# A block-quantised FFN stage: products with the block inverses on GpSimd, the residual through TensorE and ScalarE, and another order of work

### What is the reference?

```python
def fp4_quant_dequant(x):                      # blocks of 16 along the last dim
    xb = x.reshape(shape[:-1] + (shape[-1] // 16, 16))
    scale = jnp.maximum(jnp.max(jnp.abs(xb), axis=-1, keepdims=True) / 6.0, 1e-12)
    idx = jnp.searchsorted(_MID, jnp.abs(xb / scale))
    return (_GRID[idx] * jnp.sign(xb) * scale).reshape(shape)

def fp4_linear(x, w):
    return jnp.einsum('bsk,nk->bsn', fp4_quant_dequant(x), fp4_quant_dequant(w))

gate, y = fp4_linear(x, w_gate), fp4_linear(x, w_up)
out = fp4_linear(silu(gate) * y, w_down)
# used as: x = x + ffn(layernorm(x))
```

### What was edited?

In both four-bit stages the product of x or h with the block inverses moves from VectorE to GpSimd. x is added to the down product in PSUM by a product with the identity on TensorE, and ScalarE copies the sum over x, in place of VectorE's add. VectorE takes all maxima and inverses first, then rounds x of the next pair, takes statistics, and rounds h of both samples one after the other. TensorE does gate/up of the next pair's sample 0 ahead of the turn of h of sample 0. Both stages are written out for all 16 pairs, with absolute semaphore counts.

```diff
@@ -792,12 +788,21 @@
         y = [y_bank[:, u * 2 * C:(u + 1) * 2 * C] for u in range(2)]
         normed, quantised, xT_ps, xT_sb, added = (sem(n) for n in ("normed", "quantised", "xT_ps", "xT_sb", "added"))
         gu_ps, silu, gated, h_ready, hT_ps, hT_sb, y_ps = (
-            pair(n) for n in ("gu_ps", "silu", "gated", "h_ready", "hT_ps", "hT_sb", "y_ps"))
-        t_ok, u_ok = sem("t_ok"), sem("u_ok")
+            sem(n) for n in ("gu_ps", "silu", "gated", "h_ready", "hT_ps", "hT_sb", "y_ps"))
+        inv_ok, t_ok, u_ok = sem("inv_ok"), sem("t_ok"), sem("u_ok")
         left_in, back_in = pair("left_in"), pair("back_in")
-
-        chain_0, chain_h = Chain(sem("chain_0"), 6), Chain(sem("chain_h"), 2 + 3 * 6)
+        chain = Chain(sem("chain"), 0)
         block = ctx.enter_context(nc.Block())
+
+        blocks = lambda t: t[:, :, :, :].rearrange("p u h (b i) -> p (u h b) i", i=BLK)
+        x_stream = (blocks(xn), blocks(xa), blocks(xu), x_max[:, :], x_inv[:, :], blocks(xq))
+        h_stream = [(h[:, u], ha[:, u], hu[:, u], h_max[:, u], h_inv[:, u], hq[:, u]) for u in range(2)]
+
+        def nth_x(k):
+            return 3 * k - 2 if k else 0
+
+        def nth_h(k, u):
+            return 3 * k + 2 + u if k < n_k - 1 else 3 * k + 1 + u
 
         if scratch is not None:
 
...
@@ -813,28 +818,63 @@
                     sp.dma_start(core.x[:, pair_of, :, :],
                                  scratch[pair_of].rearrange("b (h p) c -> p b h c", h=2)).then_inc(back_in[k % 2], 16)
 
+        @block.gpsimd
+        def _(pool):
+
+            def scale(stream, nth):
+                t, inv = stream[0], stream[4]
+                reach(pool, inv_ok, nth + 1)
+                pool.tensor_tensor(t, t, inv[:, :, None].broadcast_to(t.shape), ALU.mult).then_inc(t_ok, 1)
+
+            scale(x_stream, nth_x(0))
+            for k in range(n_k):
+                if k + 1 < n_k:
+                    scale(x_stream, nth_x(k + 1))
+                for u in range(2):
+                    scale(h_stream[u], nth_h(k, u))
+
         @block.vector
         def _(dve):
-            prime(dve, [quantised, added, t_ok], gated, h_ready)
-            blocks = lambda t: t[:, :, :, :].rearrange("p u h (b i) -> p (u h b) i", i=BLK)
-
-            x_stream = (blocks(xn), blocks(xa), blocks(xu), x_max[:, :], x_inv[:, :], blocks(xq))
-            h_stream = [(h[:, u], ha[:, u], hu[:, u], h_max[:, u], h_inv[:, u], hq[:, u]) for u in range(2)]
 
             def gate_times_up(k, u):
-                dve.wait_ge(silu[u], done(k + 1))
-                chain_h.link(dve, dve.tensor_tensor(h[:, u].rearrange("p b i -> p (b i)").rearrange(
-                    "p (h f) -> p h f", h=2), sg[:, u], up, ALU.mult))
-                dve.sem_inc(gated[u], 1)
-
-            def finish(k):
-
-                dve.wait_ge(y_ps[1], done(k + 1))
-                both = core.x[:, bass.ds(k * 2, 2), :, :]
-                dve.tensor_tensor(both, both, y_bank.rearrange("p (u h c) -> p u h c", u=2, h=2),
-                                  ALU.add).then_inc(added, 1)
+                reach(dve, silu, 2 * k + u + 1)
+                reach(dve, hT_ps, 2 * (k - 1) + u + 1)
+                dve.tensor_tensor(h[:, u].rearrange("p b i -> p (b i)").rearrange("p (h f) -> p h f", h=2), sg[:, u],
+                                  up, ALU.mult).then_inc(gated, 1)
+
+            def block_maxima(stream):
+                return chain.mark(dve.tensor_reduce(stream[3], stream[0], AX, ALU.max, apply_absolute_value=True))
+
+            def inverses(streams, marks):
+                for i, (t, a, u, amax, inv, out) in enumerate(streams):
+                    chain.wait(dve, marks[i])
+                    marks[i] = chain.mark(dve.tensor_scalar(amax, amax, 1.0 / 6.0, 1e-12, ALU.mult, ALU.max))
+                for i, (t, a, u, amax, inv, out) in enumerate(streams):
+                    chain.wait(dve, marks[i])
+                    marks[i] = chain.mark(dve.reciprocal(inv, amax))
+                for i, (t, a, u, amax, inv, out) in enumerate(streams):
+                    chain.wait(dve, marks[i])
+                    dve.tensor_scalar(inv, inv, NUDGE, None, ALU.mult).then_inc(inv_ok, 1)
+
+            def round_to_grid(stream, nth):
+                t, a, u, amax, inv, out = stream
+                reach(dve, u_ok, nth + 1)
+                chain.link(dve, dve.scalar_tensor_tensor(out=t, in0=a, scalar=1.5, in1=u, op0=ALU.max, op1=ALU.add))
+                chain.link(dve, dve.scalar_tensor_tensor(out=t, in0=a, scalar=1.5, in1=t, op0=ALU.max,
+                                                         op1=ALU.subtract))
+                return dve.scalar_tensor_tensor(out=out, in0=t, scalar=-1.0 / SHRINK, in1=amax[:, :, None].broadcast_to(
+                    t.shape), op0=ALU.mult, op1=ALU.mult)
+
+            def round_x(k):
+                reach(dve, xT_ps, k)
+                round_to_grid(x_stream, nth_x(k)).then_inc(quantised, 1)
+
+            def round_h(k, u):
+                round_to_grid(h_stream[u], nth_h(k, u)).then_inc(h_ready, 1)
+
+            def stats(k):
                 if scratch is None:
-                    dve.wait_ge(added, done(k + 1))
+                    dve.wait_ge(added, k + 1)
                     core.take_stats(dve, k)
                 elif k >= LAG:
                     returned(k - LAG)
@@ -844,147 +884,149 @@
                 dve.wait_ge(back_in[k % 2], 16 * (k // 2 + 1))
                 core.take_stats(dve, k)
 
-            def step(k, first, left):
-                chain_h.body(k)
+            reach(dve, normed, 1)
+            inverses([x_stream], [block_maxima(x_stream)])
+            round_x(0)
+            for k in range(n_k):
                 gate_times_up(k, 0)
-                dve.wait_ge(hT_ps[0], done(k))
-                if left:
-                    dve.wait_ge(normed, done(k + 2))
-                    dve.wait_ge(xT_ps, done(k + 1))
-                    last = quantise(dve, chain_h, [x_stream, h_stream[0]], t_ok,
-                                    lambda i: dve.wait_ge(u_ok, done(3 * k + i + 2)), lambda: gate_times_up(k, 1))
-                    last[0].then_inc(quantised, 1)
-                    last[1].then_inc(h_ready[0], 1)
-                else:
-                    quantise(dve, chain_h, h_stream[:1], t_ok, lambda i: dve.wait_ge(u_ok, done(3 * k + 2)),
-                             lambda: gate_times_up(k, 1))[0].then_inc(h_ready[0], 1)
-                dve.wait_ge(hT_ps[1], done(k))
-                quantise(dve, chain_h, h_stream[1:], t_ok,
-                         lambda i: dve.wait_ge(u_ok, done(3 * k + (4 if left else 3))),
-                         None if first else lambda: finish(k - 1))[0].then_inc(h_ready[1], 1)
-
-            dve.wait_ge(normed, done(1))
-            quantise(dve, chain_0, [x_stream], t_ok, lambda i: dve.wait_ge(u_ok, done(1)))[0].then_inc(quantised, 1)
-            if scratch is None:
-                pipelined(dve, n_k, step)
-            else:
-                for k in range(n_k):
-                    step(k, k == 0, min(2, n_k - 1 - k))
-            finish(n_k - 1)
+                now, marks = [], []
+                if k + 1 < n_k:
+                    reach(dve, normed, k + 2)
+                    now.append(x_stream)
+                    marks.append(block_maxima(x_stream))
+                reach(dve, gated, 2 * k + 1)
+                now.append(h_stream[0])
+                marks.append(block_maxima(h_stream[0]))
+                inverses(now, marks)
+                gate_times_up(k, 1)
+                reach(dve, gated, 2 * k + 2)
+                inverses(h_stream[1:], [block_maxima(h_stream[1])])
+                if k + 1 < n_k:
+                    round_x(k + 1)
+                if k:
+                    stats(k - 1)
+                round_h(k, 0)
+                round_h(k, 1)
+            stats(n_k - 1)
...
         @block.scalar
         def _(act):
-            prime(act, [normed, xT_sb, u_ok], silu, hT_sb)
-
-            def shrink(stream, t, a, u):
-
-                act.wait_ge(t_ok, done(stream))
-                act.activation(u, t, ACT.Copy, scale=SHRINK)
-                act.activation(a, t, ACT.Abs).then_inc(u_ok, 1)
+
+            def shrink(stream, nth):
+                reach(act, t_ok, nth + 1)
+                act.activation(stream[2], stream[0], ACT.Copy, scale=SHRINK)
+                act.activation(stream[1], stream[0], ACT.Abs).then_inc(u_ok, 1)
 
             def norm(k):
-
+                reach(act, quantised, k)
                 for u in range(2):
                     last = core.normalise_on(act, xn[:, u], k * 2 + u)
                 last.then_inc(normed, 1)
 
             def copy_x(k):
-                act.wait_ge(xT_ps, done(k + 1))
-                act.wait_ge(gu_ps[1], done(k))
+                reach(act, xT_ps, k + 1)
+                reach(act, gu_ps, 2 * k)
```

(101 more changed lines are left out.)

### Where does the old version spend its time?

The page is one execution under the profiler, slowest core; times in us unless marked ns, Lnnn a source line. Parts: engine busy times, 40 slices in busy tenths (PEclk is TensorE's granted clock), DMA queues, the critical chain, the costliest instruction groups (busy, mean ns, idle before and its releaser), DMA issues. The chain is left out here.

```text
span 2180.0 us, 41023 instructions
## 1 busy us (share of the span) xinstructions
PE 1734.6 (80%) x15249; PEld 1180.9 (54%) x15249; DVE 1483.8 (68%) x3124; ACT 1063.7 (49%) x1831; POOL 162.9 (7%) x246
## 2 busy tenths in 40 slices
PE   3899995666666888666666699887968999999788
PEld 2444443544554666445555455446745777766566
DVE  7455554899994888689999433457734777777655
ACT  1788885555544222145554100225843555555377
POOL 2000000000002333200000011530000000000000
PEclk9999997888887999878888799998968999999989
DMA  5000000000000000000010200880000000000001
GB/s 191 2 2 2 2 2 1 0 0 0 0 0 1 1 1 1 1 10 29 31 32 29 92 0 0 283 268 1 0 0 1 2 2 2 2 2 2 1 29 48
DMA packets 60196, 58.63 MB, mean 27 GB/s; under 512 B 1936, under 2 KB 59536, under 8 KB 59664
## 3 DMA queue, kind: packets, MB, share of 16 engines
q1 hardware_dynamic: 60048, 56.56, 8.1%
HBM read 47.77 MB, written 8.78 MB: 26 GB/s over the span
## 5 line engine op out<-in xcount | busy, mean ns | idle before, releaser
L634 ACT ACTIVATE spike_w<-banks 128x1024 f32<-128x1024 f32 x256 | 244.7, 1025 | 44.5 <-PE banks L669 43.4
L942 PE MATMUL banks<-weights,fp_xq 128*128 128x128 f32 x128 | 35.7, 433 | 188.5 <-DVE fp_xq L762 188.5
L1706 DVE TENSOR_REDUCE gqa_nmx<-banks 128x2 f32<-128x256 f32 x128 | 54.4, 425 | 149.7 <-PE banks L1895 149.7
L1786 ACT ACTIVATE gqa_pr<-banks 128x768 f32<-128x768 f32 x128 | 103.9, 811 | 93.4 <-PE banks L1906 88.6
L683 PE MATMUL banks<-spike_w,spike_vp 128*32 128x256 f32 x2048 | 137.9, 387 | 3.1 <-ACT spike_w L634 1.4
L950 PE MATMUL banks<-wguT,fp_xqT 128*128 128x352 f32 x256 | 126.9, 585 | 7.3 <-DVEq L828 3.8
L1346 PE MATMUL banks<-taps_w,hyena_xnT 128*128 128x384 f32 x384 | 131.1, 492 | 0.0
L1537 DVE SCALAR_TENSOR_TENSOR ternary_hl<-banks,ternary_hr 128x512 fp32r<-128x512 f32 x128 | 86.2, 691 | 64.2 <-ACT ternary_hr L1576 64.1
L942 PEld LDWEIGHTS banks<-weights,fp_xq 128*128 128x128 f32 x128 | 22.9, 216 | 195.5 <-DVE fp_xq L762 195.5
L1720 DVE RECIPROCAL gqa_total<-gqa_total 128x128 f32<-128x128 f32 x128 | 119.9, 941 | 7.7 <-ACT gqa_total L1792 7.7
L151 DVE BATCH_NORM_STATS2 st<-x 128x6 f32<-128x128 f32 (+1 forms) x512 | 110.0, 280 | 6.9 <-DMA x<-scratch 3.6
(11 more groups left out here) (257 smaller groups left out, 4398.8 us busy)
## 6 DMA issues: line engine op xcount, KB each, us to landing
hyena_toep<-filters SPq DMA_DIRECT2D x64, 512.0 KB, 8.8
x<-in_x SPq DMA_DIRECT2D x4, 1024.0 KB, 14.5
scratch<-x SPq DMA_DIRECT2D x16, 256.0 KB, 2.1
x<-scratch SPq DMA_DIRECT2D x16, 256.0 KB, 2.8
out<-x SPq DMA_DIRECT2D x16, 256.0 KB, 2.3
raw_weights<-in_wr SPq DMA_DIRECT2D x1, 2400.0 KB, 17.3
raw_weights<-in_wr SPq DMA_DIRECT2D x1, 1187.5 KB, 12.1
weights<-in_wf SPq DMA_DIRECT2D x1, 1096.5 KB, 7.1
```

Source lines behind the costliest of these rows:

```text
L634: act.activation(w[:, u % RING, 2 * half:2 * half + 2, :, :].rearrange("p g m n -> p (g m n)"), banks_of(u, half).rearrange("p a n -> p (a ...
L1786: act.activation(pr[:, n % 2, u], Y2, ACT.Exp).then_inc(expd, 1)
```

### What were the times without the change?

| | value |
|---|---|
| profiled execution / its span | 2181.93 us / 2180.0 us |
| first four-bit stage | about 370 to 655 us of the span |
| second four-bit stage | about 925 to 1226 us |
| 370 to 655 us: VectorE, TensorE, ScalarE, GpSimd busy | 256.67, 187.31, 140.42, 0.00 us |
| 425 to 625 us: VectorE busy, granted TensorE clock | 182.15 of 200 us, 0.82 |
| VectorE, one operation on 128x704 / 128x512 | 0.88 to 0.89 / 0.69 us |
| VectorE, the three small ones on 128x44 (L738, L739, L740) | 0.186, 0.401, 0.186 us |
| ScalarE: one shrink pass 128x704 (L885, L886) | 0.784, 0.775 us |
| ScalarE: SiLU (L902), x copy (L897), h copies (L907, L908) | 0.740, 0.600, 0.598 + 0.370 us |
| GpSimd in the window stage: TENSOR_TENSOR 128x512 (L1040) | 1.493 us |

### What did the forecast say?

A longer loop through TensorE was to bound the kernel: 17.4 us at full clock, 1 to 2 more for the lowered clock, so 18.4 to 19 a pair against 18.09, 16 us slower: 2198 us, 8 times in 10 within 2158 to 2245.

### Did it help?

New time over old: 1.0315, so slower.

The changed kernel takes 2251.26 us (median of 4 runs, 2250.69 to 2256.69) against 2183.65 us for the kernel before on the same chip: 67.6 us more, ratio 1.0315 (95% interval 1.0302 to 1.0328), so it is slower. Its profiled execution has a span of 2248.9 us.

A forecast was written before the change was run, and what follows sets the result against it.

The forecast's parts named there:

- 3.15 us a pair: VectorE, per pair of samples: two products 128x704 (0.888 each), one 128x512 (0.691) and the residual add (0.680) removed.
- The listed terms: Loop through TensorE between second gate products of successive pairs: VectorE work, turns, copies, gate/up, identity and down products, SiLU.
- a wait of the x copy: In the loop through TensorE: about 0.3 us because the x copy stands behind the second h shrink.
- the hand-overs: In the loop through TensorE: some ten, at 0.05 to 0.1 us each.
- the x turn's 1.1 us: TensorE's x turn in the loop, put at 1.1 us and followed by a copy of 0.6.
- 1 to 2 us a pair: TensorE's x turn and gate/up after over 4 us idle: 1 to 2 us more, at granted clock 0.50.
- GpSimd has slack: GpSimd's products: 1.49 us for 128x512, about 2.05 for 128x704, 5.6 a pair, with slack.

### Why was the prediction right on the direction and wrong on the size?

The forecast was 2198 us, with 2158 to 2245 as the range; the kernel took 2251.26 us against 2183.65 before, a ratio of 1.0315 (1.0302 to 1.0328).

**Main cause.** VectorE, busy 90% of the first four-bit stage, set the pace before. The new order closes a chain through TensorE: VectorE's product of SiLU(gate) with up for the second sample, x rounding, x turn, gate/up of the next pair, h turn, down, second h turn, gate/up, SiLU. It takes 20.48 us a pair where a pair took 18.09. Its length at full clock alone makes no loss: with TensorE's idle time filled by unused products, about every second pair kept the clock up and took 17.78 us, less than before. The loss comes from the clock. TensorE idles 5.37 us, then does the x turn and gate/up at half clock, and both now stand in the chain: 2.70 us a pair. With the new order alone, and nothing moved off VectorE, the kernel took 2234.87 us, 53.4 more than the kernel before on the same chip, of the 67.6 that the whole change costs. With all moves kept, and only x rounding put ahead of that product and two places exchanged on ScalarE, it took 2184.64, 3.1 more than before: 64.5 us back.

**The rest of the loss.** With the new order and the residual on TensorE and ScalarE, but the products on VectorE, the kernel took 2258.84 us, 75.4 more than before. So, in the new order, the residual costs about 22 us (the identity product is 0.96 us of the chain) and the products on GpSimd give about 8 back. In the old order the two moves together cost 14.1 us (2195.57 us), by other means: VectorE then idled 2.2 us twice a pair until ScalarE had shrunk what GpSimd multiplied.

**Right: what is saved on VectorE is not gained.** The prediction took 3.15 us a pair off VectorE and said that a chain through TensorE would hold the time instead. VectorE was busy 72% of the first four-bit stage in the changed kernel, 90% before, and idled 79.3 us of 305 for the SiLU of the next sample alone.

**Right: most terms of the chain.** The listed terms add up to 17.1 us, and with 0.3 for a wait of the x copy to 17.4. Taken in the seven steps between rows of the trace, five came within 0.2 us of the measured ones; the identity product was put at 0.86 us and took 0.96. The other two are the misses below. Three slips didn't matter much: the hand-overs named beside the terms were not added, and are within the measured steps; the x turn's 1.1 us is already a time at half clock (at full clock it took 0.66); and 17.4 with 1 to 2 us more is 18.4 to 19.4, not 19.

**Wrong in size: the clock.** 1 to 2 us a pair were allowed for work at half clock, and the central time, 18.6 us a pair, holds 1.2 of them. Gate/up behind the idle took 4.71 us in place of 2.4, 2.3 us more: the granted clock fell to 0.50 (1.2 GHz) before the x turn and rose only as gate/up ended. In the kernel before the clock fell as well, behind 5.49 us of idle time, but rose some 4.3 us after the x turn began, here 6.3 us after; the h turn stood there in the place where TensorE now stops for 0.69 us. What sets the moment was not isolated. With the idle time ahead filled by unused products the kernel took 2200.52 us, 19.0 over before in place of 67.6. The Trainium skill, page "TensorE: Matmul & The Clock Gate", section "HAM oscillation — how this bites in real kernels", tells of the like in another kernel: bursts of matmuls shorter than the wait for the next all start at the low clock, and the price is paid in each iteration. This case's trace agrees on the slow start and the price, 5.37 us idle and then 0.50 in pair after pair; its bursts, of some 15 us, are longer than the wait.

**Missing from the sum: GpSimd holds up VectorE.** That GpSimd has slack was right of its own time (4.2 us of work a pair) and missed the collision, for which the sum has no term. One VectorE rounding operation on 128x512, run beside GpSimd's product of h, took 1.76 us in place of 0.69, and it lies on the chain: 1.07 us a pair. With no product on GpSimd it took 0.69 again. GpSimd's product, begun while VectorE's operation before it was running, took 1.76 us in place of 1.39. The Trainium skill, page "SBUF — State Buffer", section "SBUF: two separate sides", says that a VectorE operation with two SBUF inputs and a GpSimd operation that reads SBUF exclude each other for the whole instruction, and that the one that starts second waits. The trace agrees to within 0.14 us: GpSimd's product ended at 517.89 us, and VectorE's operation, begun at 516.68, ended 0.55 us later, where it takes 0.69 alone. VectorE's statistics, with one input, took their usual 0.86 us beside a GpSimd product in the kernel that rounds x ahead of the second gate product.

**Wrong: a small wait.** 0.3 us were put down for the x copy behind the second h shrink. The x copy began 0.03 us after the x turn's end; GpSimd's products took 1.06 and 1.39 us where nothing held them up, less than the 1.5 and 2.05 scaled from another stage. The 1.493 us behind that was a mean over operations of 1.27 to 1.99 us.

**What adds up and what does not.** From the forecast 18.6 us a pair, 1.1 more for the clock, 1.07 for the collision and 0.3 less for the wait give 20.47, and 20.48 was measured. But these terms can't be taken off one by one. With the products alone back on VectorE the collision was gone, a product of 0.89 us stood in the chain again, and its first step was 0.14 us shorter; gate/up stayed longer at the low clock (4.83 us), the pair kept its 20.47 us, and the kernel was no faster than the changed one. There the clock took back what was saved ahead of it.

### What carries over to other kernels?

When work leaves the engine that sets the pace, write down the closed chain that the new order makes, from an operation to its like one iteration on, across in-order engines: its sum is a floor of its own, beside the busy time that is left on each engine. Rounding that feeds the next iteration's matmuls goes into a wait of its engine, ahead of work that only feeds this iteration. Where TensorE idles some 5 us, as here, take the durations of what follows from rows at the low clock, and ask whether the new order puts that work into the chain. And look at which VectorE operations with two SBUF inputs will run beside GpSimd.

### What did the runs show of the hardware that was not expected?

The clock can fall with hardly any idle time ahead: with filler, TensorE was busy 34.61 of 40 us and idle at most 1.05 us at a stretch, and still the granted clock went from 1.00 to 0.50 within gate/up of about every second pair. And a saving just ahead of a slow stretch is returned only in part. The changed kernel's pairs grew from 19.67 us towards 20.48, the rest to it halving each time (0.81, 0.40, 0.21, 0.10), while gate/up behind the idle time grew from 4.31 us to 4.71: starting earlier against the moment at which the clock rises means more work at half speed. Its early length is from the start of gate/up to that of the h turn here:

```profile
398.95 1.54 PE L991 MATMUL banks<-wguT,fp_xqT 128*128 128x352 f32 x2 [0.69 <-ACT fp_xqT L932]
...
403.26 0.82 PE L1002 MATMUL banks<-weights,fp_hq 128*128 128x128 f32 x6
```

That the two go together is read from the rows; no run set the moment of the rise by itself, so what fixes it stays open.
